# A graph network on one core: SP fetches one chunk of every fourth unit instead of every eighth

**Trace summary.** The page is one execution under the profiler, slowest core; times in us unless marked ns, Lnnn a source line. Parts: engine busy times, 40 slices in busy tenths (PEclk is TensorE's granted clock), DMA queues, the critical chain, the costliest instruction groups (busy, mean ns, idle before and its releaser), DMA issues.

```text
span 6959.0 us, 52228 instructions
## 1 busy us (share of the span) xinstructions
PE 3454.9 (50%) x11399; PEld 2621.0 (38%) x11399; DVE 1367.2 (20%) x5033; ACT 436.1 (6%) x1183; POOL 4409.6 (63%) x4662
## 2 busy tenths in 40 slices
PE   1466666666666544444444444444444444444444
PEld 1354444444444433333333333333333333333333
DVE  4232222222222211111111111111111111111110
ACT  3110010101011000000000000000000000000000
POOL 4656666666666666666666666666666666666666
PEclk7677777777777655555555555555555555555555
DMA  4122222222222211111111111111211112111111
GB/s 129 54 59 61 63 64 65 62 64 63 62 63 64 60 48 52 50 51 52 48 51 51 52 51 48 51 54 46 52 52 51 49 51 52 51 50 51 52 51 52
DMA packets 272694, 391.98 MB, mean 56 GB/s; under 512 B 85491, under 2 KB 185368, under 8 KB 272376
## 3 DMA queue, kind: packets, MB, share of 16 engines
q0 software_dynamic: 148928, 305.30, 16.9%
q1 hardware_dynamic: 123448, 83.30, 3.9%
HBM read 336.92 MB, written 51.34 MB: 56 GB/s over the span
## 4 chain that ended last, share of the span: by engine, by line
SPq 49%; issue 41%; another core or an unknown queue 4%; POOL 2%; DVE 2%; PE 1%; DMA 1%; ACT 1%; DVEq 0%; POOLq 0%; ACTq 0%
SPq L435 43%; SPq L431 5%; POOL rows L491 2%; SPq L324 0%; DVE win L1187 0%; SPq L360 0%; PE bank L875 0%; PE bank L906 0%; DMA rows<-table,idx 0%; ACT acc L554 0%; DVE stats L982 0%; DMA spare<-table 0%; SPq L377 0%; SPq L383 0%
## 5 line engine op out<-in xcount | busy, mean ns | idle before, releaser
L491 POOL DMA_INDIRECT rows<-table,idx x4590 | 4346.1, 947 | 2518.9 <-issue 1325.2
L906 PE MATMUL bank<-win,rows 128*128 128x48 f32 x6204 | 1971.8, 427 | 1985.7 <-DMA rows<-table,idx 1863.9
L906 PEld LDWEIGHTS bank<-win,rows 128*128 128x128 f32 x6204 | 1537.2, 313 | 2439.2 <-DMA rows<-table,idx 2155.1
L875 PE MATMUL bank<-win,rows 128*128 128x192 f32 x3104 | 902.9, 418 | 592.6 <-DMA rows<-table,idx 315.6
L875 PEld LDWEIGHTS bank<-win,rows 128*128 128x128 f32 x3104 | 626.5, 236 | 827.7 <-DMA rows<-table,idx 427.0
L1102 DVE TENSOR_TENSOR acc<-acc,bank 128x48 f32 x1173 | 236.6, 202 | 2849.0 <-remote 1241.1
L1187 DVE TENSOR_SCALAR win<-iota,key,sw_col 128x192 f32<-128x192 f32 x1563 | 500.4, 386 | 0.1
L614 ACT ACTIVATE tile_T<-acc 128x128 f32<-128x128 f32 x196 | 60.5, 309 | 3437.9 <-issue 2392.3
L790 PE MATMUL bank<-sums,W1s 128*128 128x192 f32 (+1 forms) x784 | 251.8, 493 | 16.2 <-ACT sums L656 11.3
L790 PEld LDWEIGHTS bank<-sums,W1s 128*128 128x128 f32 x784 | 211.3, 298 | 38.4 <-ACT sums L656 33.7
L1140 DVE TENSOR_TENSOR st<-bank,x_rows 128x128 f32<-128x128 f32 x98 | 28.6, 292 | 995.0 <-remote 501.8
(11 more groups left out here) (108 smaller groups left out, 1181.8 us busy)
## 6 DMA issues: line engine op xcount, KB each, us to landing
rows<-table,idx POOLq DMA_INDIRECT x4590
spare<-table SPq DMA_DIRECT2D x4480, 0.5 KB
table<-st SPq DMA_DIRECT2D x147, 256.0 KB
x_rows<-table SPq DMA_DIRECT2D x49, 128.0 KB
x_rows<-in_x_dram SPq DMA_DIRECT2D x48, 128.0 KB
h_rows<-table SPq DMA_DIRECT2D x48, 128.0 KB
out_dram<-st SPq DMA_DIRECT2D x48, 128.0 KB
acc<-in_x_dram SPq DMA_DIRECT2D x13, 448.0 KB, 5.2
```

What stands on the lines that cost most here:

```text
L491: eng.indirect_dma_start(out=rows[:, slot, :], out_offset=None, in_=table[:, :], in_offset=bass.IndirectOffsetOnAxis(ap=idx[:, slot:slot + ...
L875: ins = eng.matmul(half_ps[v % 2 * 2 + h][:, q % 2 * RW:(q % 2 + 1) * RW], chunk_rows(0, u, q * CG + k), wide[:, v % 2, q * CG + k, :], st ...
L906: ins = eng.matmul(agg_ps[v][:, q * W:(q + 1) * W], chunk_rows(r, u, q * CG + k), window[:, v * UC + q * CG + k, :], start=(k == 0), stop= ...
```

**Starting point.**

| what | value |
|---|---|
| median of 3 runs (lowest to highest) | 6951.41 us (6945.59 to 6958.26) |
| the profiled execution, its span | 6960.82 us, 6959.0 us |
| PE busy, PEld busy | 3454.9 us (50%), 2621.0 us (38%) |
| POOL busy | 4409.6 us (63%) |
| DVE, ACT busy | 1367.2 us (20%), 436.1 us (6%) |
| gathers of POOL from the tables | 4,590, of 947 ns in the mean, idle before them 2518.9 us |
| row DMAs of SP into `spare` | 4,480, of 0.5 KB each |
| granted TensorE clock by stretch | 0.73 in round 1 (300 to 2,330 us), 0.50 in rounds 2 and 3 |

**Computes.**

```python
h = relu(layernorm(x))
ew = (edge_weight - min) / (max - min + 1e-8)
# rounds 1 and 2: two layers, each with 4 relations r
def conv(x, W, root, bias):
    m = sum_r (edge_type == r)[:, None] * (x[src] @ W[r])
    return segment_sum(m * ew[:, None], dst) + x @ root + bias
x = x + conv(relu(conv(h, W1, root1, b1)), W2, root2, b2)
# round 3
h = relu(layernorm(x))
x = x + segment_sum(edge_weight[:, None] * h[src], dst) @ W.T + b
```

**Change tried.** SP's share goes from the last chunk of every eighth unit to the chunk 12 (the first of the last group) of every fourth unit: 71 chunks, 9,088 rows, from the second four units on. GpSimd gathers 4,618 chunks in place of 4,654. SP issues 32 of the rows in a unit's turn. The semaphores of the slots are fewer: the last two chunks of a group count on one, and TensorE waits for both at the first of them; other waits are left out or moved where another wait implies them. In the second four units of round 1 the indices come in halves of a unit. The codes (source times 4 plus type) for round 2 are computed per unit and not at once. The last tile of a round has buffers of its own, so that its steps come in another order.

```diff
-SE = 8
+SE = 4
+    SK = UC - CG
+        s_row = [[sem(f"s_row{g}_{k}") for k in range(CG - 1)] for g in range(RING * UG)]
-        def is_single(r, u, k=UC - 1):
-            return k == UC - 1 and u % SE == SE - 1 and (r > 0 or u >= SE)
+        def rows_signal(u, k):
+            return s_tail[k] if u == NU - 1 else s_row[u % RING * UG + k // CG][min(k % CG, CG - 2)]
+        def by_sp(r, u):
+            return u % SE == SE - 1 and (r > 0 or u >= SE)
+        def is_single(r, u, k=SK):
+            return k == SK and by_sp(r, u)
+        def wait_rows(eng, r, u, k):
+            if u == NU - 1:
+                eng.wait_ge(s_tail[k], 16 * (r + 1))
+            elif is_single(r, u, k):
+                n = single_number(r, u // SE)
+                so_far = len(range(n, single_number(r, 0 if r else 1) - 1, -2))
+                eng.wait_ge(s_single[r][n % 2], 16 * P * so_far)
+            elif k == SK and u % RING == RING - 1:
+                eng.wait_ge(rows_signal(u, k), single_gathers(r, u))
+            elif k % CG < CG - 1:
+                v = u % RING
+                per_round = NI if v < last_units - 1 else NI - 1
+                both = 2 if k % CG == CG - 2 else 1
+                eng.wait_ge(s_row[v * UG + k // CG][k % CG], 16 * both * (r * per_round + u // RING + 1))
...
             def singles(r, u):
-                if u < RING:
+                if u < 2:
                     if r > 0:
-                        single_rows(r, 0, u * P // RING, (u + 1) * P // RING)
+                        single_rows(r, 0, u * P // 2, (u + 1) * P // 2)
...
             def gather_unit(table, r, i, v):
-                eng.wait_ge(s_idx, u + (r * NU + 1))
+                halves = r == 0 and RING <= u < 2 * RING
+                if halves:
+                    eng.wait_ge(s_idx_part, u - RING + 1)
+                else:
+                    eng.wait_ge(s_idx, u + (r * NU + 1))
                 for k in range(chunks_of(u)):
+                    if halves and k == HC:
+                        eng.wait_ge(s_idx, u + 1)
...
-                        gather(table, v * UC + k, s_row[v * UC + k])
+                        gather(table, v * UC + k, rows_signal(u, k))
...
@@ TensorE, rounds 2 and 3 @@
                         for k in range(n):
-                            ins = eng.matmul(agg_ps[v][:, q * W:(q + 1) * W], chunk_rows(r, u, q * CG + k), window[:, v * UC + q * CG + k, :],
+                            slot = v * UC + q * CG + k
+                            wait_rows(eng, r, u, q * CG + k)
+                            if k == CG - 1 and q == UG - 1 and RING - 1 <= u < NU - 1:
+                                eng.wait_ge(s_window, u * 2 + ((r - 1) * 2 * NU + 4))
+                            ins = eng.matmul(agg_of(u, v, q)[:, q * W:(q + 1) * W], chunk_rows(r, u, q * CG + k), window[:, slot, :],
                                              start=(k == 0), stop=(k == n - 1))
...
@@ VectorE, the indices @@
+                if r == 1:
+                    eng.scalar_tensor_tensor(out=to, in0=of, scalar=float(R), in1=type_col[:, c:c + n],
+                                             op0=ALU.mult, op1=ALU.add).then_inc(s_idx, 1)
```

More of the change, by code:

```diff
@@ L54, in build @@
     assert D == P and RD == 512 and NU == NT and NT % 2 == 0 and last_units == 2 and NI > 4
-    assert NG <= 512 and MB >= 4 and CT > 1 and NSLOT <= P and NG > (NU - 1) * UG + 2
+    assert NG <= 512 and MB >= 4 and CT > 1 and NSLOT <= P and NG == (NU - 1) * UG + 3 and NT % 4 == 2
     table0 = nc.dram_tensor("table0", (N, D), fp32, kind="Internal").ap()
@@ L146, in build @@
         s_idx, s_eq, s_window = sem("s_idx"), sem("s_eq"), sem("s_window")
-        s_row = [sem(f"s_row{k}") for k in range(NSLOT)]
+        s_row = [[sem(f"s_row{g}_{k}") for k in range(CG - 1)] for g in range(RING * UG)]
+        s_tail = [sem(f"s_tail{k}") for k in range(last_chunks)]
         s_agg, s_acc = sem("s_agg"), sem("s_acc")
@@ L214, in columns, with single_number, single_buffer, single_gathers @@
             return acc[:, bass.ds(t * P, n * P)]
[L216 to L220, removed]
+        def rows_signal(u, k):
[4 more added lines that the diff above has]
+            return k == SK and by_sp(r, u)
+        def single_number(r, j):
+            return r * NO + j - 1
+        def single_buffer(n):
+            return spare[:, n % 2, :]
+        def single_gathers(r, u):
+            units_so_far = [(p, w) for p in range(r + 1) for w in range(RING - 1, NU if p < r else u + 1, RING)]
+            return 16 * sum(not is_single(p, w) for p, w in units_so_far)
+        def wait_rows(eng, r, u, k):
[12 more added lines that the diff above has]
+                eng.wait_ge(s_row[v * UG + k // CG][k % CG], 16 * both * (r * per_round + u // RING + 1))
+        def chunk_rows(r, u, k):
+            if is_single(r, u, k):
+                return single_buffer(single_number(r, u // SE))
+            return rows[:, u % RING * UC + k, :]
         def paced(r, u, k):
@@ L240, in x_loads, with inner_of, wide_row_of, agg_of @@
             return 16 * (pairs_of(s) + ((NT // 2 - 1) % 2 == s))
-        def is_single(r, u, k=UC - 1):
-            return k == UC - 1 and u % SE == SE - 1 and (r > 0 or u >= SE)
[L246 to L257, removed]
         def fin_of(t, s):
             return end_ps if isinstance(t, int) and t == NT - 1 else fin_ps[s]
+        def inner_of(t, s):
+            return hT[:, 0, :] if isinstance(t, int) and t == NT - 1 else tile_T[:, s, :]
+        def wide_row_of(t, s):
+            if isinstance(t, int) and t == NT - 1:
+                return sums[:, 0, :, :].rearrange("p g w -> p (g w)")[:, 0:RD]
+            return st[:, s, :]
+        def agg_of(u, v, q):
+            return agg_ps[v + 1] if u == NU - 1 and q == LASTQ else agg_ps[v]
         def wide_of(t):
@@ L343, in _ @@
             for to, arr in ((single_src, src), (single_code, etype)):
-                eng.dma_start(to[:, :], arr[0:last].rearrange("(j c e) -> j c e", c=SE * UC, e=P)[:, SE * UC - 1, :]
+                eng.dma_start(to[:, :], arr[0:last].rearrange("(j c e) -> j c e", c=SE * UC, e=P)[:, (SE - 1) * UC + SK, :]
                               ).then_inc(s_single_list, 16)
@@ L535, in _ @@
             with eng.Else():
-                for k in range(NSLOT):
-                    eng.wait_ge(s_row[k], 16)
+                for of_group in s_row:
+                    for k in range(CG - 1):
+                        eng.wait_ge(of_group[k], 32 if k == CG - 2 else 16)
                 eng.sem_inc(s_clear)
@@ L603, in own_turned @@
                 eng.wait_ge(s_hturn, t + 1)
-                wait(eng, s_own0, t - 1)
                 eng.activation(hT[:, s, :], turn_ps[:, 0:P], ACT.Copy).then_inc(s_hT, 1)
             def prep(r, t, s):
-                wait(eng, s_fin, t + (r * NT - 1))
+                if not isinstance(t, int):
+                    wait(eng, s_fin, t + (r * NT - 1))
                 hold(eng, t)
                 if r == 0:
-                    eng.activation(tile_T[:, s, :], columns(t), ACT.Relu, bias=b1s[:, 0:1]).then_inc(s_prep, 1)
+                    eng.activation(inner_of(t, s), columns(t), ACT.Relu, bias=b1s[:, 0:1]).then_inc(s_prep, 1)
                 else:
@@ L616, in wide_out @@
             def wide_out(t, s, n):
+                if not isinstance(t, int) or t < NT - 1:
+                    wait(eng, s_stored[s], n * 16)
                 eng.wait_ge(s_fin, t + 1)
-                wait(eng, s_stored[s], n * 16)
-                eng.activation(st[:, s, :], wide_of(t)[:, :], ACT.Copy).then_inc(s_fin_a, 1)
+                eng.activation(wide_row_of(t, s), wide_of(t)[:, :], ACT.Copy).then_inc(s_fin_a, 1)
             def own_out(t):
@@ L628, in finish0 @@
             def finish0(t, s, n):
-                wide_out(t, s, n)
+                if not isinstance(t, int):
+                    wide_out(t, s, n)
+                    own_out(t)
+                    return
                 own_out(t)
+                if t < NT - 1:
+                    wait(eng, s_stored[s], n * 16)
+                eng.activation(wide_row_of(t, s), wide_of(t)[:, :], ACT.Copy).then_inc(s_fin_a, 1)
             def finish1(t, v, n, events):
@@ L637, in finish1 @@
                 eng.wait_ge(s_shift, t + (events + 1))
-                eng.wait_ge(s_stored[v // 2], n * 16 + stored_by(1, 0, 0))
+                if not isinstance(t, int):
+                    eng.wait_ge(s_stored[v // 2], n * 16 + stored_by(1, 0, 0))
                 normalise(st[:, v // 2, s * 2 * D:s * 2 * D + D], fin_of(t, s)[:, 0:D], s, 0).then_inc(s_fin_a, 1)
@@ L669, in unit @@
                             sums_out(u - 1, v - 1, q, 2)
-                        if q == 2:
+                        if q == 2 and u != 0:
                             own_turned(u, v % 2)
@@ L677, in unit @@
                             ins.then_inc(s_norm, 1)
+                        if q == UG - 1 and u == 0:
+                            own_turned(u, v % 2)
```

(137 more changed lines are left out.)

45 lines of the change are left out of this document (15 added, 30 removed).

**After the run.** The edit cost 27.4% of the run time.

The changed kernel takes 8869.7 us (median of 8 runs, 8849.83 to 8880.74), the kernel before 6955.79 us (median of 8 runs): a ratio of 1.2744, 95% interval [1.2723, 1.2765]. The profiled execution took 8878.73 us, its span is 8876.9 us.

A forecast was written before the change was run, and what follows sets the result against it. SP's single-row queue was taken to bound the kernel: 250 us per eight units where 187 us stood adds 63 x 12.2 x 3 = 2,300 us, with 30 us granted to other parts; forecast 9,220 us, range 8,750 to 9,650 us.

The forecast's parts named there:

- SP as the bound: SP's queue, nearly all on the line fetching single rows, bounds the kernel; TensorE waits for such rows 28 times, 405.6 us.
- The seesaw: SP needs 1.82 us per row while GpSimd gathers, 0.51 us while it stands still; GpSimd needs 1.25 us per gather.
- a fast price: SP fetching rows while GpSimd stands still: 7.14 / 14 = 0.51 us per row; 85 rows take 43 us per four units.
- One price of 1.82 us per row beside gathers: SP fetching rows while GpSimd gathers: 21.85 / 12 = 1.82 us each, so 43 rows come in 79 us of gathers.
- the forecast of 125 us per four units: Four units after the change: 79 us of gathers, 43 us with GpSimd standing still, 3 us for stores and loads.
- 30 us granted to the folded waits and new orders: Folded waits, half-unit indices and new round ends act on engines that wait for SP anyway; 30 us granted.
- The strongest way to end faster: Folded waits let SP keep 0.51 us beside gathers, TensorE's 405.6 us vanish, about 6,500 us; faster by over 0.2%: chance 0.05.

**Why the prediction was right on cause and direction, and 350 us too high.**

The main cause of the measured time, 8869.7 us against 6955.8 us before: SP, which issues single rows one by one, was already the queue that set the time, and the change doubles its rows from 4,480 to 9,088. With the share alone put back to every eighth unit the changed kernel took 6918.1 us; with the share alone changed the kernel before took 8671.2 us; with 71 chunks of half the rows it took 7033.2 us. So it is the number of rows that counts. Before, SP set the time by a small margin only: without any rows for SP the changed kernel took 6803.2 us.

**SP as the bound: right.** The prediction read it from the chain of waits, in which SP's queue and time without a visible wait make 90% before; after the change they make 97%. The Trainium skill says in "Perfetto Trace Analysis", under Identifying the Most-Contended Engine, that the most-contended engine is the one with the highest occupancy, and that for DMA one has to find which DMA resource binds. Here the busy shares alone would name GpSimd, with 63% before and 49% after, the highest of the five; what binds is SP, which has no busy time in these profiles. The skill's "DMA: Bandwidth & Descriptors" says, under Issuing engines are not separate DMA queues, that the sequencer's time to start a DMA "is usually small relative to the DMA itself". The trace shows another case: with 9,088 rows of 512 bytes, at 0.51 us each with GpSimd standing still and more beside gathers, that time is the kernel's time.

**The seesaw: right as a mechanism.** The prediction let GpSimd stand still for as long as SP needs for the rest of its rows, at a fast price. GpSimd's stops of 8 us and more grew by 2225.8 us. There are two of them per four units in round 3, as the loads of the tiles' rows wait behind single rows too.

**One price of 1.82 us per row beside gathers, for all three rounds: the step that failed.** It was read from one stretch of 12 rows in round 3 of the kernel before. By it about 770 us were added in every round, 2,300 us in all. Measured were 451, 672 and 802 us, together with the start 1917.9 us. Over whole rounds of the changed kernel a row beside gathers took 1.01, 1.35 and 1.55 us in the mean. With GpSimd standing still it took 0.61, 0.59 and 0.59 us, where 0.51 us was assumed. Put into the prediction's sum, these prices give about 112, 123 and 127 us per four units; measured were 110.8 us in round 1 (20 stretches from 515.81 to 2731.77 us), 121.3 us in round 2 (the round's 2971.8 us over 24.5 stretches) and 127.2 us in round 3 (16 stretches from 6804.57 to 8839.82 us). So the forecast of 125 us per four units held in round 3 partly by luck, since one price was too high and the other too low.

The price depends on how long the gathers have run unbroken: in round 3 of the changed kernel SP issued about a row per us in the first 12 us behind a stop, but 5 rows in 16 us late in a run. In round 1 the runs are short (mostly 4 to 12 gathers, in round 3 mostly 16 to 24), and SP stays near 1 us per row beside them. The test of it: pauses of 1.71 us after every eight gathers, 561 in all, brought the changed kernel from 8869.7 to 7509.9 us. It isn't the gathers' bytes: with a quarter of them the kernel took 8948.2 us. What in the chip slows SP during an unbroken run is open.

**30 us granted to the folded waits and new orders: right in size at one share, wrong in sign at the other.** At every eighth unit they gave 0.56%, about 39 us. At every fourth unit the kernel with the share alone was 199 us faster than the whole change. The traces point to the way: in round 3 the whole change leaves 84 unbroken runs of gathers, the share alone 112, and a row beside gathers takes 1.55 us and 1.21 us. Which part of the change removes the breaks is open. One candidate is that the first chunk of a group is now handed over in place of its last, so that GpSimd's pacing, which counts begun groups, stops it at other places; moving the chunk alone was not tried.

**The strongest way to end faster, that the folded waits take SP's slow price away and leave 6,500 us: did not happen.** SP's price stayed. The time also couldn't have got there: without any rows for SP the kernel took 6803.2 us, with GpSimd's gathers as 58% of its chain and 218 stops of GpSimd of 2 to 8 us beside them, and the 71 gathers that SP takes over are worth 89 us, so that an estimated 6,710 us is the least. That way counted TensorE's 405.6 us of waits for SP's rows as time to be won; without any rows for SP these waits are gone, and the kernel, with 35 gathers more than before, was only 153 us faster than before.

**What to carry to other kernels.**

In these profiles an engine that only issues has no busy share; look for it in the chain of waits, and count instructions times price before giving it more work. Where two engines slow each other, take the price of an instruction in the rhythm that the change will produce, not from one stretch of the kernel before, since the change moves the mix. And work moved off a busy engine onto a queue is worth only what it saves there: 35 chunks at SP saved GpSimd 44 us of gathers, and the changed kernel without any rows for SP was 115 us faster than with that share.

**What the runs showed of the hardware.**

SP's instructions slow down while GpSimd issues indirect gathers back to back. A row DMA of 512 bytes cost SP 0.51 us with GpSimd standing still, and 3.2 us in the mean late in an unbroken run of gathers (5 rows in 16 us). Register moves on SP, which move no data, were slowed as well: in the trace of the changed kernel one took 0.07 us in the median with GpSimd standing still, counted from the end of the instruction before it, and 0.71 us beyond the first 10 us of an unbroken run. The price didn't fall with the gathers' bytes (302.94 and 79.10 MB at the same 147,776 packets), and a pause of 1.71 us every eight gathers took most of the slowing away: 0.71 to 0.75 us per row over whole stretches.
